# Layer 0's attention in a new order: a shorter opening, looks ten ahead, the row of maxima prepared between scores and looks and sent by the scalar queue

## What was changed

The opening runs the eight looks of step 0 without the second query projection and the output weights between them, then the first score products of tile 1 ("T"), the maximum, its row, and only then the second projection, tile 0's score products, the output weights (now in the banks `pv` and `work`) and two more looks. Step 0 gets a list of its own. From step 1 on the looks run two beyond the next step's eight (ten ahead) instead of four; the next step's maximum "M" stands in the third group, its transposition "m" after the fourth group's scores, the projection "q" after the third group's scores, with the rest of the query ("e") apart from it. The DMA of the row of maxima leaves by ScalarE's queue, ahead of the step's last exponential, instead of by SyncE's. In the last step the closing items "n" and "g" move.

```diff
@@ -342,64 +342,76 @@
 STEPS = 2 * STEPS0
 LOOKS0 = 8
 AT_TURN, AT_LOGITS = QUADS0 + 1, QUADS0 + 2
-TURN_AT, ROOT_AT, NORMAL_AT, LEAD_AT, EXP_AT = 2, 12, 4, 7, 3
-STATISTICS_BEHIND = 8
+TURN_AT, ROOT_AT, NORMAL_AT, LEAD_AT, EXP_AT = 2, 15, 4, 9, 5
+STATISTICS_AT, REST_AT = 11, 10
 LAST = STEPS0 - 1
 SUMMED_LAST = NT - 1
 GATES_AT, TURN_SECOND_AT = NT + 3, 2 * NT - 2
 HALF = TPB
 VALUES_BEHIND = 2
-LOOKS_AHEAD = 4
+LOOKS_AHEAD = 2
 LOOKS_OPENING = LOOKS0 + 2
+EARLY = {(AT_TURN, 1): "R", (AT_LOGITS, 1): "X", (AT_LOGITS + 1, 0): "P"}
 SUMS = NT - 2
 
 
+def look_item(at):
+
+    return ("s",) + divmod(at, LOOKS0)
+
+
 def opening():
 
-    looks = [("s",) + divmod(x, LOOKS0) for x in range(LOOKS_OPENING)]
-    return ([("q", 0, 0), ("H", 0, 0)] + looks[0:3] + [("q", 1, 0), looks[3], ("G", 0, 0), looks[4], ("G", 1, 0)]
-            + looks[5:8] + [("M", 0, 0), ("m", 0, 0), looks[8], looks[9]])
+    looks = [look_item(at) for at in range(LOOKS_OPENING)]
+    return ([("q", 0, 0), ("e", 0, 0), ("H", 0, 0)] + looks[0:LOOKS0]
+            + [("T", 0, 1), ("M", 0, 0), ("m", 0, 0), ("q", 1, 0), ("e", 1, 0), ("T", 0, 0), ("G", 0, 0), looks[LOOKS0],
+               ("G", 1, 0), looks[LOOKS0 + 1], ("B", 0, 0)])
+
+
+def first_step():
+
+    s = [look_item(LOOKS_OPENING + x) for x in range(LOOKS0)]
+    return ([("S", 0, 0), ("S", 0, 1), s[0]]
+            + [("S", 0, 2), ("V", 0, 0), ("S", 0, 3), s[1], ("a", 0, 1), ("V", 0, 1), s[2]]
+            + [("S", 0, 4), ("S", 0, 5), ("q", 2, 0), s[3], ("e", 2, 0), ("V", 0, 2), s[4], ("V", 0, 3)]
+            + [("S", 0, 6), s[5], ("M", 1, 0), ("S", 0, 7), ("V", 0, 4), ("m", 1, 0), s[6], ("V", 0, 5)])
 
 
 def group_of(g, i):
 
     n, j = divmod(g, 2)
-    if g == 0 and i < 2:
-        looks = [divmod(LOOKS_OPENING + 3 * i + a, LOOKS0) for a in range(3)]
-    else:
-        looks = [divmod(LOOKS0 * (g + 1) + LOOKS_AHEAD + 2 * i + a, LOOKS0) for a in range(2)]
-    looks = [("s",) + look for look in looks if look[0] < STEPS]
-    out = looks[0:1] + [("S", g, 2 * i), ("S", g, 2 * i + 1)]
-    if i == 1 and g < STEPS - 1:
+    last = g == STEPS - 1
+    looks = [look_item(LOOKS0 * (g + 1) + LOOKS_AHEAD + 2 * i + a) for a in range(2)]
+    if g == 1 and i == 0:
+        looks = [look_item(LOOKS_OPENING + LOOKS0 - 1 + a) for a in range(3)]
+    looks = [look for look in looks if look[1] < STEPS]
+    out = [("n", n - 1, 0)] if last and i == 0 else []
+    out += looks[0:1] + [("S", g, 2 * i), ("S", g, 2 * i + 1)]
+    if i == 1 and not last:
         out.append(("a", g, 1))
+    if i == 2 and g + 2 < STEPS:
+        out.append(("q", g + 2, 0))
+    if i == 3 and not last:
+        out.append(("m", g + 1, 0))
     out += looks[1:2]
-    if i == 1 and 0 < g < STEPS - 1:
+    if i == 2 and g + 2 < STEPS:
+        out.append(("e", g + 2, 0))
+    if i == 2 and not last:
         out.append(("M", g + 1, 0))
-    if i == 0 and g + 2 < STEPS:
-        out.append(("q", g + 2, 0))
+    if i == 0 and (n, j) in EARLY:
+        out.append((EARLY[n, j], 0, 0))
     if i == 1 and j == 0 and n:
         out.append(("l", n - 1, 0))
-    if i == 2 and g + 1 < STEPS:
-        out.append(("m", g + 1, 0))
     if i == 2 and j == 0 and n:
         out.append(("r", n - 1, 0))
-    if i == 0 and j == 1 and n:
+    if i == 0 and j == 1 and n and not last:
         out.append(("n", n - 1, 0))
-    if i == 1 and j == 1 and n:
+    if i == (2 if last else 1) and j == 1 and n:
         out.append(("g", n - 1, 0))
-    if i == 3 and (n, j) == (AT_TURN, 0):
-        out.append(("R", 0, 0))
-    if i == 3 and n == AT_LOGITS:
-        out.append((("X", "P")[j], 0, 0))
     for u in range(2 * i - VALUES_BEHIND, 2 * i + 2 - VALUES_BEHIND):
-        if NT * g + u >= 0:
-            out.append(("V",) + divmod(NT * g + u, NT))
+        out.append(("V",) + divmod(NT * g + u, NT))
         if u % 2 == 0:
             out += looks[2:3]
-    if i == 0 and g == 0:
-        out.append(("B", 0, 0))
-    if i == 1 and g == 0:
-        out.append(("M", 1, 0))
     return out
 
 
...
 
-    out = opening()
-    for g in range(STEPS):
+    out = opening() + first_step()
+    for g in range(1, STEPS):
         for i in range(NT // 2):
             out += group_of(g, i)
...
-        works = [item for item in order if item[0] in "qmlgRXPW"]
+        works = [item for item in order if item[0] in "qmlgRXPW" and item != ("m", 0, 0) or item == ("G", 1, 0)]
...
-            return lane[0] if at < LOOKS_OPENING and at % 2 else look
+            return lane[0] if at < LOOKS0 and at % 2 else look
...
-            def top_rows(g):
-
-                sp.wait_ge(work_read, work_at[("m", g, 0)] + 1)
-                sp.dma_start(q_row[g % 2][0:P:D0, :].bitcast(F32), mrow[g % 2][:, :].bitcast(F32)).then_inc(tops_in[g % 2], 16)
...
-            top_rows(0)
...
-                if g + 1 < STEPS:
-                    top_rows(g + 1)
...
+            def top_rows(g):
+
+                if g:
+                    act.wait_ge(work_read, work_at[("m", g, 0)] + 1)
+                else:
+                    act.wait_ge(value_read, 1)
+                nc.scalar.dma_start(q_row[g % 2][0:P:D0, :].bitcast(F32), mrow[g % 2][:, :].bitcast(F32)).then_inc(tops_in[g % 2], 16)
...
+                    load_exp_table(nc, m)
                 elif kind == "G":
 
-                    act.wait_ge(value_filled, g + 1)
-                    ins = nc.scalar.copy(m.g_all[:, 4 * g:4 * g + 4, :].rearrange("p g e -> p (g e)"), lane[1][:, g, :])
                     if g:
-                        ins = nc.scalar.copy(m.g_last[:, :, :].rearrange("p g e -> p (g e)"), lane[1][:, 1, 2 * E:4 * E])
-                        load_exp_table(nc, m)
-                    ins.then_inc(value_read, 1)
+                        act.wait_ge(work_filled, work_at[(kind, g, x)] + 1)
+                    else:
+                        act.wait_ge(value_filled, 2)
+                    bank = work if g else pv
+                    ins = nc.scalar.copy(m.g_all[:, 4 * g:4 * g + 4, :].rearrange("p g e -> p (g e)"), bank[:, :])
+                    if g:
+                        ins = nc.scalar.copy(m.g_last[:, :, :].rearrange("p g e -> p (g e)"), bank[:, 2 * E:4 * E])
+                    ins.then_inc(work_read if g else value_read, 1)
...
+                elif kind == "m" and g == 0:
+                    top_rows(0)
                 elif kind == "S":
+                    if x == NT - 1 and g + 1 < STEPS:
+                        top_rows(g + 1)
                     exponential(g, x)
...
-                v.wait_ge(work_filled, work_at[("m", g, 0)] + 1)
+                if g:
+                    v.wait_ge(work_filled, work_at[("m", g, 0)] + 1)
+                else:
+                    v.wait_ge(value_filled, 1)
                 if g >= 2:
 
                     v.wait_ge(tops_in[g % 2], 16 * (g // 2))
-                nc.vector.scalar_tensor_tensor(mrow[g % 2][:, :], work[0:2 * TPB, 0:P], -1.0, tcol[:, g, :],
-                                               ALU.mult, ALU.subtract).then_inc(work_read, 1)
+                nc.vector.scalar_tensor_tensor(mrow[g % 2][:, :], (work if g else pv)[0:2 * TPB, 0:P], -1.0, tcol[:, g, :],
+                                               ALU.mult, ALU.subtract).then_inc(work_read if g else value_read, 1)
 
...
-                if kind == "q":
+                if kind == "e":
                     rest_of_query(g)
...
-                if at >= LOOKS_OPENING:
+                if at > LOOKS0:
...
-            def scores(g, kt):
-                at = unit_of(g, kt)
+            def terms(g, kt):
                 if kt == 0:
 
                     pe.wait_ge(work_read, work_at[("q", g, 0)] + 1)
-                if kt == 0 and g == 0:
-
+                elif g == 0 and kt == 1:
+
+                    pe.wait_ge(work_read, work_at[("q", g, 0)] + 1)
                     pe.wait_ge(step_split, 2)
-                    pe.wait_ge(value_read, 2)
-                    pe.wait_ge(look_read, LOOKS_OPENING)
-                    pe.wait_ge(row_set, 3)
-                if at >= 2:
-
-                    pe.wait_ge(exp_done, at - 1)
-                keys = ts(kt, P)
-                buf = lane[kt % 2]
-                terms = [(step_lead, q_lead[g % 3]), (step_rest, q_lead[g % 3]), (step_lead, q_rest[g % 3])]
-                for i, (k, q) in enumerate(terms):
+                    pe.wait_ge(shift_read, NBLK)
+                if g == 0 and kt == 0:
+
+                    pe.wait_ge(look_read, LOOKS0)
+                if unit_of(g, kt) >= 2:
+
+                    pe.wait_ge(exp_done, unit_of(g, kt) - 1)
+                for i, (k, q) in enumerate([(step_lead, q_lead[g % 3]), (step_rest, q_lead[g % 3]), (step_lead, q_rest[g % 3])]):
                     for h in R2:
                         rows = slice(D0 * h, D0 * (h + 1))
-                        ins = nc.tensor.matmul(buf[:, h, :], k[rows, keys], q[rows, :], start=(kt < 2 and i == 0),
```

(34 more changed lines are left out.)

## The program it belongs to

```python
def _L0_attn_ref(z, wq, wk, wv, fcq_w, fcq_b, fck_w, fck_b, fcv_w, fcv_b, fco_w, fco_b):
    q = z @ wq @ fcq_w + fcq_b
    k = z @ wk @ fck_w + fck_b
    v = z @ wv @ fcv_w + fcv_b
    scores = jnp.einsum('bihd,bjhd->bhij', q, k) / scale
    attn = jax.nn.softmax(scores, axis=-1)
    out = jnp.einsum('bhij,bjhd->bihd', attn, v)
    return out.reshape(b, n, N_HEAD * D_V) @ fco_w + fco_b
x = L0_attn_z
x = x + _L0_attn_ref(_layernorm(x), ...)
x = x + _L0_ffn_ref(_layernorm(x), ...)
x = x + _L1_attn_ref(_layernorm(x), ...)
x = x + _L1_ffn_ref(_layernorm(x), ...)
```

## Baseline

| what | value |
|---|---|
| time before, median of 3 | 551.86 us (550.85 to 552.72) |
| the profiled execution's own time | 550.82 us |
| its span, slowest core (6) | 549.1 us, cores 543.5 to 549.1 us |
| TensorE busy | 502.5 us (92%) |
| VectorE busy | 346.3 us (63%) |
| ScalarE busy | 265.9 us (48%) |
| GpSimd busy | 270.0 us (49%) |

### One profiled run, no edit

The page is one execution under the profiler, slowest core; times in us unless marked ns, Lnnn a source line. Parts: engine busy times, 40 slices in busy tenths (PEclk is TensorE's granted clock), DMA queues, the critical chain, the costliest instruction groups (busy, mean ns, idle before and its releaser), DMA issues. The chain is left out here.

```text
span 549.1 us, 7665 instructions; the slowest of 8 cores (543.5 to 549.1 us)
## 1 busy us (share of the span) xinstructions
PE 502.5 (92%) x2890; PEld 278.8 (51%) x2890; DVE 346.3 (63%) x582; ACT 265.9 (48%) x373; POOL 270.0 (49%) x166
## 2 busy tenths in 40 slices
PE   3978989999999999999999999999696978898997
PEld 1645444434444444444444444357473545566697
DVE  3675686677677756766866776658564768550312
ACT  2523444545534544454565345337463654455743
POOL 0351867776686687668659669005244202133000
PEclk9876999999999999999999999899799989999999
DMA  7210001110100100101001004300000296641000
GB/s 210 81 20 27 1 4 37 41 38 2 41 0 3 39 2 4 37 2 41 0 2 40 3 2 121 126 0 1 1 1 5 48 179 138 155 126 40 1 0 11
DMA packets 12804, 22.38 MB, mean 41 GB/s; under 512 B 4831, under 2 KB 7968, under 8 KB 12640
## 3 DMA queue, kind: packets, MB, share of 16 engines
q1 hardware_dynamic: 12704, 21.89, 15.7%
q10 hardware_dynamic: 64, 0.02, 0.0%
HBM read 16.92 MB, written 0.25 MB: 31 GB/s over the span
## 5 line engine op out<-in xcount | busy, mean ns | idle before, releaser
L604 POOL TENSOR_TENSOR psum_k<-psum_k,prob 128x1024 f32<-128x1024 f32 x90 | 215.7, 2397 | 92.8 <-DVE psum_k L772 60.7
L744 DVE TENSOR_REDUCE mx<-look 128x2 f32<-128x1024 f32 x123 | 150.6, 1224 | 81.4 <-PE look L913 81.4
L646 ACT ACTIVATE prob<-lane 128x1024 f32<-128x1024 f32 x128 | 124.8, 1022 | 152.5 <-PE lane L940 107.9
L963 PE MATMUL pv<-prob,c_all 128*64 128x512 f32 x512 | 126.0, 612 | 0.0
L913 PE MATMUL look<-k_lead,q_lead 64*128 64x512 f32 x246 | 61.4, 494 | 8.2 <-DVE mx L744 7.8
L963 PEld LDWEIGHTS pv<-prob,c_all 128*64 128x64 f32 x512 | 31.1, 137 | 62.5 <-issue 49.4
L913 PEld LDWEIGHTS look<-k_lead,q_lead 64*128 64x128 f32 x246 | 23.6, 188 | 74.3 <-DVE mx L744 49.1
L940 PE MATMUL lane<-q_lead,step_lead 64*128 64x512 f32 x256 | 52.5, 402 | 0.6 <-ACT prob L646 0.6
L940 PE MATMUL lane<-q_rest,step_lead 64*128 64x512 f32 x256 | 52.1, 395 | 0.0
L940 PE MATMUL lane<-q_lead,step_rest 64*128 64x512 f32 x256 | 52.0, 397 | 0.0
L1398 POOL TENSOR_TENSOR hid_rest<-hid,hid_lead 128x512 fp32r<-128x512 f32 x16 | 20.6, 1289 | 50.7 <-ACT hid_lead L1344 50.6
(11 more groups left out here) (321 smaller groups left out, 711.8 us busy)
## 6 DMA issues: line engine op xcount, KB each, us to landing
w_all<-in_experts SPq DMA_DIRECT2D x9, 512.0 KB, 3.8
rb<-scratch_sums SPq DMA_DIRECT2D x14, 256.0 KB
whole<-in_experts SPq DMA_DIRECT2D x3, 512.0 KB, 3.6
kk<-k_head SPq DMA_DIRECT2D x3, 512.0 KB, 6.9
kk<-kr SPq DMA_DIRECT2D x1, 1536.0 KB, 13.6
cs<-in_cs SPq DMA_DIRECT2D x1, 1024.0 KB, 7.0
hidden<-in_hidden SPq DMA_DIRECT2D x1, 768.0 KB, 9.1
fkb<-in_fkb SPq DMA_DIRECT2D x1, 520.0 KB, 8.4
```

The source lines that it names most:

```text
L604: nc.gpsimd.tensor_tensor(total, total, prob[kt][:, :, :], ALU.add).then_inc(summed, 1)
L646: nc.scalar.activation(prob[kt][:, :, :], lane[kt % 2][:, :, :], ACT.Exp, scale=D0 ** -0.5).then_inc(exp_done, 1)
L744: nc.vector.reduce_max(mx[g % 2][:, x % 2, :, x // 2], look_of(g, x)[:, :, :], AX.X).then_inc(look_read, 1)
L963: ins = nc.tensor.matmul(pv[D0 * h:D0 * (h + 1), :], m.c_all[:, kt, :], prob[kt][:, h, :], start=(kt == 0), stop=(kt == NT - 1))
```

## Timing with the edit

The edit cost 1.2% of the run time.

The changed kernel takes 558.87 us (median of 4) against 552.29 us before (median of 4): a ratio of 1.0124, 95% interval 1.0094 to 1.0154. It is slower, where 544.5 us was forecast.

A forecast was written before the change was run, and what follows sets the result against it. TensorE was taken to set the time in the steady steps, leaving little to win there; 551.9 less 8 (opening) less 1.5 (last step) plus 2 (new waits) gave 544.4, say 544.5 us, range 540.5 to 550.0 us.

The forecast's parts named there:

- that the row would be in time: Row of maxima, each step: its transposition stands only about 3.6 us of TensorE work ahead of the product reading it.
- the strongest way to end slower: Row of maxima about 1 us late in each of 15 steps, costing 15 us: about 557 us; slower given 0.12.
- The opening: Step 0: looks back to back, first exponential at 41 to 42 us, TensorE leaving at about 56 us; 8 us won.
- The last step: End of attention: TensorE's wait of 2.4 us in the last step is loosened; 1.5 us credited.

## Review

### Why the prediction was wrong

The change was forecast to win about 7 us (544.5 us); it took 558.87 us against 552.29 us before, a ratio of 1.0124 (1.0094 to 1.0154). The main cause is that the row of maxima, the 4 KB that a DMA puts beside the queries for the first score tiles of each of the 16 steps, reaches TensorE late. With two small edits that only bring the rows in time, and all the rest of the change left in, the kernel took 548.4 us, a ratio of 0.9923 (0.9890 to 0.9955) to the kernel before. The stretches of attention that the rows touch shrank by 6.8 us, as much as the whole loss of 6.6 us; another 3.5 us came back behind attention, for a reason that is not shown.

**The step that failed: that the row would be in time.** The prediction counted about 3.6 us of TensorE work between the transposition of the maxima and the product that reads the row. Where nothing stood in the way this was enough: the row was written and sent within 0.8 us of its transposition and was in use as soon as 1.7 us after that. But the sum had no term for other work of VectorE's, or for other transfers, in between.
- Before the last step VectorE was not free. The chain that forms the first layer's expert gates, some 6.5 us, hangs on tile 7's score item, and the new list has the transposition behind that item. VectorE took them in the list's order, so the row was written 4.8 us after its transposition; TensorE waited 3.7 us, ScalarE 5.3 us, and the clock then fell to 1.2 GHz for 3.4 to 6.8 us. With the transposition moved ahead of this item in that one step, the stretch from the row of step 14 (of 0 to 15) to attention's last exponential went from 39.2 to 34.2 us, and the clock fell on no core there.
- Before five odd steps the DMA was not undisturbed. SyncE used to send the row and then two transfers of 256 KB that spread the inverse row sums; with the row moved to ScalarE's queue and later in the step, these transfers leave ahead of it, and the row takes 3.9 us from issue to use in one such step, against 1.7 us without them. By its packets, the row's data move from 1.2 us after the issue when alone, and from 2.0 to 2.8 us after it beside these transfers. With the transfers held until the row had landed, all five waits vanished. The Trainium skill says in "DMA: Bandwidth & Descriptors", section "Issuing engines are not separate DMA queues", that transfers of the scalar and the sync engine run on the same 16 DMA engines and interleave; the trace agrees, since the other queue did not spare the row those 2.2 us.

The forecast did name a late row as the strongest way to end slower, but as 1 us in each of 15 steps. It was 0.2 to 1.0 us in five steps, by a collision, and 3.7 us in one, by VectorE's order; that its 557 us for this case lies near the 558.87 us measured is luck. The sum of waits, 7.2 us, was also not what the row cost: the five small waits (3.6 us in all) gave back 1.8 us when removed, while TensorE's waits for VectorE's reductions grew from 2.9 to 5.7 us, and the one large wait gave back 5.0 us.

**The opening: right direction, size off.** The forecast was 8 us, with the three looks that are left for later paid and 2 us taken off for new waits; the median core won 2.7 us from the first query projection to the product that adds step 1's row (42.3 to 39.6 us), of which about 1 us is those three looks. The forecast let the clock stay up because TensorE no longer stands idle, and that is not what the cores show. On the slowest core, and on core 1 of the same execution, from 24 to 42 us:

```profile
24.00:42.00 18.00, 17.68 (x48) 7.89 (x47) 11.74 (x12) 4.94 (x8) 11.02 (x12) 0.53 0.25 68
```
```profile
24.00:42.00 18.00, 15.38 (x70) 7.76 (x70) 13.88 (x17) 7.35 (x13) 11.83 (x13) 1.00 0.25 68
```

TensorE is busy 17.68 of 18 us on one core and 15.38 us on the other, but at a mean clock of 0.53 and of 1.00: 48 matmuls against 70. The opening's looks were taken to be bound by VectorE's reductions of 1.22 us. On the slowest core a look's products took 0.79 us, and so did the product between two looks, so that a look came every 1.45 us; on core 1 these took 0.50 us and a look came every 1.13 us. On six cores the clock fell to 1.2 GHz within some 2 us of the first projection and stayed there for 13.7 to 20.5 us, and their first exponential starts 21 to 24 us after the first projection; the two cores at full clock needed 17.6 us, where the forecast had 18.5 to 19.5 us. From there to step 1's row all eight took 17.2 to 17.3 us. So the new list reached the forecast size only at full clock: 34.8 us to step 1's row, against 43.7 us on the core of the kernel before that the forecast was worked out on (20.5 us of it at 1.2 GHz) and 39.2 us on the best core before (6.8 us). Whether a core kept the clock went with its start: in the traces of the changed kernel and of three variants of it with the same opening, 11 of the 13 cores whose first projection began 22.95 us or later in their span stayed at full clock through the opening, and none of the 19 that began earlier. Why that is so, and why the busy cores stay at the low clock so long, is not settled here.

**The last step: right.** 1.5 us were credited. The wait of 2.4 us is gone, and with the rows in time the way from step 15's row to the last exponential takes 15.5 us, not 17.9; two of the three looks left over are paid just ahead of it, in step 14.

**What the forecast left out: the part behind attention.** Its sum has no term for it, and in the profiled execution before it took nearly the same on every core (191.7 to 192.5 us). In the changed kernel it takes 191.4 to 197.5 us, and the three cores at 195.4 us and more are where the clock falls more often; the slowest core of the execution is one of them. Nothing of that part was edited. A delay of 2.5 us put at the end of attention in the kernel before, and no other edit, cost 0.94% (0.55 to 1.33%), some 5 us; from the last exponential the cores then took 195.1 to 200.2 us, the delay included. So a shift of its start can be enough to lengthen it, and the slowest core is timed: between the two profiled executions the median core of a die grew by 4.6 to 5.4 us (546.6 and 547.4 to 551.2 and 552.8 us), the slowest by 7.9 us (549.1 to 557.0 us). The kernel before is not free of such swings: in 21 of its executions its slowest core spanned 548.9 to 555.0 us, the longest at a mean clock of 0.954, the shortest at 0.969. Which starts are good and which bad stays open.

### What to carry to other kernels

When a small hand-over between engines is moved later in an in-order list, look at each engine it passes for what now stands ahead of it, step by step and not in a typical step: here one side chain in one step cost 5 us, and transfers on another queue in five steps cost 2 us. The size of a wait does not give its price; take it away and see what the next wait takes back, or what the clock gives in addition. And where the slowest of several cores is timed, a delay can cost more than its own length: 2.5 us put in cost some 5 us here.

### What the runs showed of the hardware

- A 4 KB row sent by ScalarE's queue was in use 1.7 us after its issue when alone, and 3.9 us after it with two 256 KB transfers of SyncE's queue issued 0.8 and 0.2 us ahead of it.
- One and the same stretch of the program took 191.4 to 197.5 us on eight cores of one execution, with 3.4 to 23.9 us of it at 1.2 GHz. In a kernel in which it took 191.7 to 192.5 us, a delay of 2.5 us put into it made it 195.1 to 200.2 us.
- TensorE busy 98% of 18 us (17.68 us) ran at 1.2 GHz for 17.1 us on one core, while another core of the same execution ran the same opening at 2.4 GHz throughout.
